# Cross attention of a fused block: other order of maxima, copies and key tiles, partial results in PSUM, inputs loaded in the stage before

## The diff under test

Keys and values: the first weights (two heads of keys, one pair of values) are loaded and split in `queries`, which no longer waits for its last stores; that wait now stands only ahead of the loads of the queries. TensorE takes three key tiles, not two, ahead of turning the maxima in an even unit. ScalarE puts the high halves of the odd unit's probabilities between and behind the score copies of the even unit, and in an even unit takes its exponentials together. VectorE writes the first partial maximum (and a partial sum in even units) to PSUM, takes one sum in place of two and an addition for odd units, at the beginning of the even unit, and places a key tile between the two maxima. The last unit interleaves exponentials and high halves, has one low half on VectorE and its denominators in a bank of their own before the product is done. The first inputs of `attention_output` are loaded in the last units of `cross_attention`.

```diff
+class EarlyWeights:
...
+    def load(self, sp):
+        sp.dma_start(self.wk_raw[:, 0], self.wk[0]).then_inc(self.wk_in[0], 16)
+        sp.dma_start(self.wv_raw[:, :, :], self.wv[0]).then_inc(self.wv_in, 16)
+        sp.dma_start(self.wk_raw[:, 1], self.wk[1]).then_inc(self.wk_in[1], 16)
...
+class OutputInputs:
...
+    def load(self, sp, j):
+        sp.dma_start(self.o_raw, self.o_dram[:, j].rearrange("b d n -> d b n")).then_inc(self.arrived, 16)
+        for h in range(2):
+            sp.dma_start(self.w_raw[h], self.wo[j][:, 2 * h:2 * h + 2]).then_inc(self.arrived, 16)
...
+        def d_ps(j, alone=False):
+            if alone:
+                return m_ps[:, 0, :]
+            return o_ps[:, j % 2, NQ:2 * NQ]
...
+                if j == NKV - 2 and last:
+                    sp.wait_ge(o_out[0], (b * (NKV // 2) + j // 2 + 1) * 16)
+                    sp.wait_ge(ctx_lo_set, B * NT)
+                    sp.wait_ge(wv_split, B * NKV // 2)
+                    following.load(sp, 0)
...
                 sp.dma_start(bk_sb[:, :], bk).then_inc(bias_in, 16)
                 sp.dma_start(bv_sb[:, :], bv).then_inc(bias_in, 16)
-                weights(0, 1, True)
+                for i in range(2):
+                    sp.wait_ge(early.q_out[i], (NKV // 2 + 1) * 16)
+                for i in range(2):
+                    sp.dma_start(q_raw[:, i], q_dram[0, i]).then_inc(q_in[i], 16)
                 weights(0, 2)
...
+            def low(b, j, start=0):
+                for p in range(start, NP):
...
-                low(b, j)
+                low(b, j, 1 if last and j == NKV - 1 else 0)
...
+                    if alone and p == 1:
+                        denominators(b, j, True).then_inc(sum_full, 1)
+                if alone:
+                    end.then_inc(o_full, 1)
+                else:
+                    denominators(b, j).then_inc(o_full, 1)
...
-                    for _ in range(2):
+                    for _ in range(3):
...
-                copies(b, j)
                 if j % 2 == 0:
+                    copies(b, j, 0, 3)
+                    if not alone:
+                        high(b, j - 1, 0)
+                    copies(b, j, 3, NG)
+                    if not alone:
+                        high(b, j - 1, 1)
+                    key_tile(b, j + 1, 0)
                     if not alone:
                         high(b, j - 1, 2)
+                    key_tile(b, j + 1, 1)
+                    if not alone:
                         high(b, j - 1, 3)
-                    key_tile(b, j + 1, 0)
-                    key_tile(b, j + 1, 1)
+                    key_tile(b, j + 1, 2)
                     diagonal(b, j)
-                    exponential(b, j, 0)
-                    key_tile(b, j + 1, 2)
-                    exponential(b, j, 1)
                     key_tile(b, j + 1, 3)
-                    exponential(b, j, 2)
-                    exponential(b, j, 3)
+                    for p in range(NP):
+                        exponential(b, j, p)
                     high(b, j, 0)
                     high(b, j, 1)
                     value_tile(b, j, 0)
-                    high(b, j, 2)
                     if not alone:
                         with_bias(b, j - 1)
+                    high(b, j, 2)
                     high(b, j, 3)
                     for g in range(1, NG):
                         value_tile(b, j, g)
-                else:
-                    keys = has_keys(j, last)
+                elif has_keys(j, last):
+                    copies(b, j, 0, NG)
                     diagonal(b, j)
-                    if keys:
-                        key_tile(b, j + 1, 0)
+                    key_tile(b, j + 1, 0)
                     with_bias(b, j - 1)
                     exponential(b, j, 0)
-                    if keys:
-                        key_tile(b, j + 1, 1)
+                    key_tile(b, j + 1, 1)
                     exponential(b, j, 1)
+                    key_tile(b, j + 1, 2)
                     exponential(b, j, 2)
-                    if keys:
-                        key_tile(b, j + 1, 2)
                     exponential(b, j, 3)
-                    high(b, j, 0)
-                    if keys:
-                        key_tile(b, j + 1, 3)
-                    high(b, j, 1)
-            def tail(b):
-                high(b, NKV - 1, 2)
-                high(b, NKV - 1, 3)
-                with_bias(b, NKV - 1)
-            drive(act, first, group, tail)
+                    key_tile(b, j + 1, 3)
+                else:
+                    copies(b, j, 0, NG)
+                    diagonal(b, j)
+                    for p in range(NP):
+                        exponential(b, j, p)
+                        high(b, j, p)
+                        if p == NP - 2:
+                            with_bias(b, j - 1)
+            drive(act, first, group, lambda b: with_bias(b, NKV - 1))
...
-            def maxima(b, j):
+            def maxima(b, j, h):
                 n = unit(b, j)
-                for h in range(2):
-                    dve.wait_ge(s_free, n * NG + 3 * (h + 1) + NSLOT)
-                    over_chunks(mx[:, h, :], j, 3 * h, 3 * h + 3, ALU.max).then_inc(mx_step, 1)
-                dve.wait_ge(mx_step, n * 3 + 2)
-                nc.vector.tensor_tensor(mx[:, 0, :], mx[:, 0, :], mx[:, 1, :], ALU.max).then_inc(mx_step, 1)
-                r = rows(NC - 1)
+                first, r = m_ps[:, 1, :], rows(NC - 1)
+                if h == 0:
+                    dve.wait_ge(s_free, n * NG + 3 + NSLOT)
+                    if n > 0:
+                        dve.wait_ge(sub_set, n * NP)
+                        dve.wait_ge(sum_set, n)
+                    over_chunks(first, j, 0, 3, ALU.max).then_inc(mx_step, 1)
+                    return
+                dve.wait_ge(s_free, n * NG + 6 + NSLOT)
+                over_chunks(mx[:, 0, :], j, 3, 6, ALU.max).then_inc(mx_step, 1)
+                dve.wait_ge(s_free, n * NG + NG + NSLOT)
+                dve.wait_ge(mx_step, n * 3 + 1)
+                nc.vector.tensor_tensor(first[0:r], first[0:r], st[0:r, j % 2, NG - 1, :, 0], ALU.max).then_inc(mx_step, 1)
                 dve.wait_ge(mx_step, n * 3 + 3)
-                dve.wait_ge(s_free, n * NG + NG + NSLOT)
-                nc.vector.tensor_tensor(mx[0:r, 0, :], mx[0:r, 0, :], st[0:r, j % 2, NG - 1, :, 0], ALU.max).then_inc(mx_set, 1)
+                nc.vector.tensor_tensor(mx[:, 1, :], mx[:, 0, :], first, ALU.max).then_inc(mx_set, 1)
...
+            def summed(b, j):
+                dve.wait_ge(exp_set, unit(b, j) * NP + NP)
+                over_chunks(sums[:, 1, :], j, 0, NG, ALU.add).then_inc(sum_set, 1)
...
+            def summed_in_two(b, j, h):
                 n = unit(b, j)
+                done = (n + 1) // 2 * 2
                 dve.wait_ge(exp_set, n * NP + 2 * h + 2)
-                over_chunks(sums[:, h, :], j, PIECES[2 * h][0], PIECES[2 * h + 1][1], ALU.add).then_inc(sum_part, 1)
-                if h == 1:
-                    dve.wait_ge(sum_part, n * 2 + 2)
-                    nc.vector.tensor_tensor(sums[:, 2, :], sums[:, 0, :], sums[:, 1, :], ALU.add).then_inc(sum_set, 1)
-            def normalise(b, j):
+                if h == 0:
+                    dve.wait_ge(sub_set, n * NP + NP)
+                    over_chunks(m_ps[:, 1, :], j, PIECES[0][0], PIECES[1][1], ALU.add).then_inc(sum_part, 1)
+                else:
+                    over_chunks(sums[:, 0, :], j, PIECES[2][0], PIECES[3][1], ALU.add).then_inc(sum_part, 1)
+                    dve.wait_ge(sum_part, done + 2)
+                    nc.vector.tensor_tensor(sums[:, 1, :], sums[:, 0, :], m_ps[:, 1, :], ALU.add).then_inc(sum_set, 1)
...
             def group(b, j, last, alone=False):
-                maxima(b, j)
                 if j % 2 == 0:
+                    if not alone:
+                        summed(b, j - 1)
+                    maxima(b, j, 0)
                     key_tile(b, j + 1, 0)
+                    maxima(b, j, 1)
                     key_tile(b, j + 1, 1)
                     negated(b, j)
+                    key_tile(b, j + 1, 2)
                     shifted(b, j, 0)
-                    key_tile(b, j + 1, 2)
-                    shifted(b, j, 1)
                     key_tile(b, j + 1, 3)
-                    shifted(b, j, 2)
-                    shifted(b, j, 3)
-                    summed(b, j, 0)
+                    for p in range(1, NP):
+                        shifted(b, j, p)
                     if not alone:
                         normalise(b, j - 1)
                     value_tile(b, j, 0)
-                    summed(b, j, 1)
-                    for g in range(1, NG):
+                    summed_in_two(b, j, 0)
+                    value_tile(b, j, 1)
+                    summed_in_two(b, j, 1)
+                    for g in range(2, NG):
                         value_tile(b, j, g)
+                    return
```

(178 more changed lines are left out.)

63 lines of the change are left out of this document (29 added, 34 removed).

## What the kernel has to compute

```python
def _L0_xattn_ref(query, kv, Wq, bq, Wkv, bkv, Wo, bo):
    scale = 1.0 / np.sqrt(HDIM)                      # HDIM = 128, NHEAD = 32, NKV = 8, G = 4
    q = (query @ Wq + bq).reshape(B, L, NKV, G, HDIM)
    k_, v_ = jnp.split(kv @ Wkv + bkv, 2, axis=-1)
    scores = jnp.einsum('blkgd,bmkd->bkglm', q, k) * scale
    attn = jax.nn.softmax(scores, axis=-1)
    o = jnp.einsum('bkglm,bmkd->blkgd', attn, v).reshape(B, L, NHEAD * HDIM)
    return o @ Wo + bo
x = x + _L0_xattn_ref(_layernorm(x), ctx_4096, ...)
```

## The kernel as it stood

| | |
|---|---|
| time, median of 3 runs | 3031.16 us (3028.84 to 3031.89) |
| profiled execution: its time, its span | 3031.38 us, 3029.6 us |
| TensorE matmul busy | 2673.0 us, 88% of the span |
| DVE, ACT, POOL busy | 2020.8, 1445.3, 1475.9 us |
| TensorE busy from 500 to 1000 us, all cross attention | 479.18 of 500 us, granted clock 1.00 |
| VectorE, ScalarE, GpSimd busy in that stretch | 345.15, 265.59, 256.24 us |
| last queries evacuation by ScalarE | starts at 108.73 us |
| first key tile's high half by ScalarE | starts at 124.14 us |
| last normalisation of cross attention | starts at 2057.20 us |
| TensorE idle ahead of the first matmul of `attention_output` | 20.4 us |

### One profiled run, no edit

How to read it: one execution, slowest core, us unless ns; L and a number is a source line. 1 busy time by engine, 2 the same in 40 slices (tenths; PEclk the granted TensorE clock), 3 DMA queues, 4 the chain that set the end, 5 groups by cost and what they waited for, 6 DMA issues and landing times. The chain is left out here.

```text
span 3029.6 us, 43616 instructions
## 1 busy us (share of the span) xinstructions
PE 2673.0 (88%) x17160; PEld 2404.6 (79%) x17160; DVE 2020.8 (67%) x2299; ACT 1445.3 (48%) x2582; POOL 1475.9 (49%) x961
## 2 busy tenths in 40 slices
PE   8899999999999999999999999986875667996878
PEld 6799999999999999999999999985751225774666
DVE  2266766776677767676766676673459996775783
ACT  3355554555455555555545555453344442442542
POOL 2344644654554463474464474421009962685652
PEclk9999999999999999999999999998978997997779
DMA  5310110110111011011111010004230002432100
GB/s 205 110 43 22 57 43 29 48 53 23 34 53 40 24 49 57 22 50 43 36 43 51 22 57 22 29 6 178 88 131 34 0 14 91 150 132 74 47 1 14
DMA packets 92405, 168.66 MB, mean 56 GB/s; under 512 B 8450, under 2 KB 57858, under 8 KB 89146
## 3 DMA queue, kind: packets, MB, share of 16 engines
q1 hardware_dynamic: 81610, 153.75, 15.1%
q10 hardware_dynamic: 10608, 12.32, 1.2%
HBM read 146.05 MB, written 19.73 MB: 55 GB/s over the span
## 5 line engine op out<-in xcount | busy, mean ns | idle before, releaser
L299 POOL TENSOR_TENSOR xa_pt_lo<-xa_st,xa_pt_hi 128x1024 fp32r<-128x1024 f32 (+1 forms) x256 | 522.2, 2068 | 750.9 <-ACT xa_pt_hi L466 750.9
L54 PE MATMUL xa_kv_ps<-xa_wv_hi,ctx_hi 128*128 128x256 f32 (+1 forms) x1664 | 480.1, 289 | 14.6 <-DVE xa_v_lo L545 12.9
L56 PE MATMUL xa_kv_ps<-xa_wv_hi,ctx_lo 128*128 128x256 f32 (+1 forms) x1664 | 469.2, 282 | 0.0
L55 PE MATMUL xa_kv_ps<-xa_wv_lo,ctx_hi 128*128 128x256 f32 (+1 forms) x1664 | 465.7, 280 | 0.0
L54 PE MATMUL xa_kv_ps<-ctx_hi,xa_wk_hi 128*128 128x402 f32 (+1 forms) x1024 | 363.8, 355 | 14.4 <-POOL xa_wk_lo L262 11.0
L56 PE MATMUL xa_kv_ps<-ctx_hi,xa_wk_lo 128*128 128x402 f32 (+1 forms) x1024 | 354.1, 346 | 0.0
L55 PE MATMUL xa_kv_ps<-ctx_lo,xa_wk_hi 128*128 128x402 f32 (+1 forms) x1024 | 354.0, 346 | 0.0
L461 ACT ACTIVATE xa_st<-xa_st 128x1024 f32<-128x1024 f32 (+1 forms) x256 | 227.6, 901 | 226.2 <-DVE xa_st L575 222.1
L54 PEld LDWEIGHTS xa_kv_ps<-xa_wv_hi,ctx_hi 128*128 128x128 f32 (+1 forms) x1664 | 306.3, 184 | 26.9 <-DVE xa_v_lo L545 19.6
L545 DVE TENSOR_TENSOR xa_v_lo<-xa_kv_ps,xa_v_hi 128x512 fp32r<-128x512 f32 (+1 forms) x224 | 145.5, 650 | 255.9 <-ACT xa_v_hi L439 255.9
L55 PEld LDWEIGHTS xa_kv_ps<-xa_wv_lo,ctx_hi 128*128 128x128 f32 (+1 forms) x1664 | 308.2, 185 | 0.8
(11 more groups left out here) (368 smaller groups left out, 7029.6 us busy)
## 6 DMA issues: line engine op xcount, KB each, us to landing
ca_nat<-in_ctx SPq DMA_DIRECT2D x48, 512.0 KB, 4.7
ctx_raw<-in_ctx_t SPq DMA_DIRECT2D x24, 804.0 KB, 6.7
xa_wk_raw<-in_xa_wk SPq DMA_DIRECT2D x64, 256.0 KB, 2.8
xa_wv_raw<-in_xa_wv SPq DMA_DIRECT2D x32, 512.0 KB, 4.3
q_raw<-in_xa_wq SPq DMA_DIRECT2D x8, 1024.0 KB, 4.9
q_scratch<-q_q_sb ACTq DMA_DIRECT2D x8, 1024.0 KB, 4.4
xa_q_raw<-q_scratch SPq DMA_DIRECT2D x64, 128.0 KB, 2.7
o_scratch<-xa_o_sb SPq DMA_DIRECT2D x64, 128.0 KB, 1.7
```

Of the source, the lines that this page charges most:

```text
L54: nc.tensor.matmul(out, left[0], right[0], start=first, stop=False)
L55: nc.tensor.matmul(out, left[0], right[1], start=False, stop=False)
L56: return nc.tensor.matmul(out, left[1], right[0], start=False, stop=last)
L299: nc.gpsimd.tensor_tensor(by_chunk(pt_lo, p), scored(j, p).rearrange("p g q c -> p g c q"), by_chunk(pt_hi, p).bitcast(F32), ALU.subtract) ...
```

## Forecast, written ahead of the run

The prediction took TensorE to bound the stage, with no matmul removed. From 3031 us it subtracted 59 us for the body and 28 us for the ends, giving 2944 us, between 2928 and 2970 us.

## Measured

New time over old: 0.9559, so faster.

The changed kernel takes 2896.6 us (2896.02 to 2897.43, 4 runs), against 3030.27 us before on the same chips: a ratio of 0.9559, with a 95% interval of 0.9542 to 0.9575. 133.7 us went. The prediction, 2944 us with a range of 2928 to 2970, had the direction, and its range missed by 31 us.

What follows compares the result with a forecast made beforehand.

Steps and rivals of the forecast that it cites:

- TensorE bounds the stage, and no matmul goes: Rewritten stage: TensorE busy 479 of 500 us at full clock; only gaps, about 4% of the stage, and the ends can go.
- The ends give 28 us: Start and end of the stage: 11 us from weights split earlier and overlapped store waits, 12 us from inputs loaded ahead, others.
- The body gives 59 us: 32 pairs of units: three recurring TensorE gaps shrink, by 30 us (maxima), 20 us (score bank) and 9 us (value tile).
- three rows of TensorE's matmuls: TensorE's waits in the body: 33.4 us for maxima, 29.0 for a freed score bank, 12.6 for the value tile's low half.
- deductions for waits that would remain: Body: counted 30 of 33.4 us for maxima, 20 of 29.0 for score banks, 9 of 12.6 for value tiles.
- The row of 33.4 us: TensorE's wait for the maxima, read as 0.94 us in the even unit of each of 32 pairs.
- A third key tile covers the wait for the maxima, 30 us: Even unit: a third key tile, some 2.2 us of matmuls, covers TensorE's 0.94 us wait; 30 us gained.
- High halves moved between the score copies, 20 us: Score bank wait, 29.0 us: the 1.15 us high half moves behind three copies, perhaps holding the last group 0.3 us; 20 us.
- No sum ahead of the normalisation frees the value tile, 9 us: VectorE no longer sums ahead of its normalisation, giving 9 of the 12.6 us wait for the value tile's low half.

## Review

### Why the prediction was right in direction and short by 47 us

The main cause of the measured 133.7 us is that TensorE, which bounds the cross attention, lost almost all its stalls: from the first to the last score matmul the stage fell from 1900.4 to 1792.9 us, 1785.0 of which TensorE is busy. Of these 107.5 us, 49.5 were waits around the maxima and the key tiles, 26.9 waits for a score bank, 24.7 waits in the value tiles and 6.3 waits for the maxima of odd units. The other 27 us lie ahead of the first score and behind the last one, where inputs are now loaded ahead.

- **TensorE bounds the stage, and no matmul goes.** Right: as many matmuls, and full clock in both.
- **The ends give 28 us** (11 for weights split in the stage before and a wait moved off the start, 17 at the end). Near in sum, 27 us, and partly by luck: the start gave 3 us less than forecast, the end 2 us more. The first score starts 8.0 us earlier, although the stage of the queries ended 2.9 us later; its first matmul already started 2.1 us later, and why stays open. From the last score to the first product with Wo it takes 27.1 us in place of 44.1, and 1.9 us more went behind it. The traces show the waits at both ends shrink, but no run undid the loading ahead.
- **The body gives 59 us, out of 75.0 us of waits in three rows of TensorE's matmuls.** This step failed; it gave 107.5. Each wait was priced at the idle time of its row, but a matmul in front of a stall is shown busy for 0.16 us of it, and the matmuls behind it start slowly: a listed 0.33 us was 0.60 us from start to start. 33.2 of the missing 48.5 us came out of TensorE's busy time. The waits of TensorE's weight loads, on which the forecast did not draw, came to 109.6 us. They hold one wait that had no term: 10.8 us for a key tile's PSUM bank behind the turning of the maxima, 31 times about 0.35 us. The other 15 us of the miss are deductions for waits that would remain. The row of 33.4 us was also read as even units alone, where it has 29.1 us for them; odd units, with no term of their own, gave 6.3 us from start to start.
- **A third key tile covers the wait for the maxima, 30 us.** The key tiles and maxima together gave 49.5 us: 34.0 ahead of the turning, 10.9 at the key tile behind it, the rest in smaller gaps. But TensorE's order does this only with the other engines' orders: alone in the old kernel it made the time 105 us longer, since the first key bank was not freed in time and the value tiles stalled; undone alone in the new kernel it cost 110 us.
- **High halves moved between the score copies, 20 us.** Right in mechanism, short in size: putting two of them back cost 26.4 us, 25.2 of it between score matmuls, in the wait for a score bank.
- **No sum ahead of the normalisation frees the value tile, 9 us.** The value tiles gave 24.7 us, and by another way. With the sums back in their old place the new kernel took 2896.64 us, no change. With shifts and key tiles alternating again on VectorE and ScalarE it took 2983.8 us, 87 more, and TensorE waited 61.0 us for the value tile's low half. So in the new kernel it is this order, on the two engines together, that frees the value tile. Whether the sums' place alone would have helped the old kernel wasn't tried.
- **Partial results in PSUM** had no term at all, and this is the largest mechanism left out. With them in SBUF the new kernel took 2979.2 us, 83 more. VectorE's short instructions that combine two partial results then have two SBUF inputs, and one of 0.42 us took 1.82 us while a GpSimd instruction ran; in the old kernel the same kind took 0.66 and 0.79 us on average. The Trainium skill, page "SBUF — State Buffer", section "SBUF: two separate sides", states that a VectorE instruction with two SBUF inputs and a GpSimd instruction that reads SBUF exclude one another for a whole instruction; the trace agrees, with 1.82 us ending 0.28 us behind GpSimd's. With a PSUM operand all 161 of them took 0.42 us, 133 of these while GpSimd worked.

The losses of the parts undone one by one (110, 26, 0, 87 and 83 us) add up to 306 us, nearly three times what they gave together. In an even unit of the new order the maxima are ready only 0.31 us before TensorE loads them, so an order undone on one engine is paid for by TensorE. All these parts but the place of the sums are needed, and they have no prices of their own that could be added.

A rival was that VectorE's smaller work as such gave the time. It is not enough: with TensorE's order alone undone VectorE still has the smaller work, and the stage took 1901.4 us from the first to the last score, as long as before. Whether the new orders would do without the smaller work wasn't tried.

### What to carry to other kernels

On an engine that bounds a stage by many short pipelined instructions, price a stall from start to start, or by the waits of the weight loads, and not by the idle time of the matmuls' row; busy time falls too when stalls go. Before adding the gains of a reordering over several engines, lay out one period with the starts of each engine and ask which chain becomes last next. The gain is capped by the time that the bounding engine needs itself (here 1785 of 1793 us), and half of such a change can be worth less than nothing. And look at VectorE instructions with two SBUF inputs that run beside GpSimd: a free PSUM bank for one operand can be worth more than the order.

### What was not expected of the hardware

- A VectorE addition or maximum of 128x256 in float32 took 0.42 us with one PSUM operand, whatever GpSimd did. With two SBUF operands the 64 maxima of 128x256 took between 0.42 and 3.10 us (median 0.84), and each of these combinations that took over 0.43 us had GpSimd at work beside it.
- A stall of TensorE cost more than itself: behind the wait at the third value tile, the next two matmuls of 256 columns started 0.23 us apart in place of 0.12 us, in each of the 32 even units.
